# A retention layer on one core: prefix sums of the chunk states moved from VectorE to ScalarE and GpSimd, and the first pair's chunk products moved behind the last outputs

## What was changed

`state_sums` leaves VectorE. ScalarE copies the three chunk products of a pair out of PSUM in one pass (`chunk_states_evac`), and GpSimd adds them up in place (two additions per pair). The first pair's chunk products of sequence i + 1 are computed in turn i, behind `outputs(i, 2)`; for that all four value projections of i + 1, and its first key projection of pair 1, move into turn i too. The values of the last pair go to a second tile (`v_last`), which ScalarE copies into `v` at the start of the turn. `turn_states` of pairs 0 and 1 come later in TensorE's order, behind `turn_x2` and `hidden(b, 2)`, and `gn_moments(i, 0)` and `(i, 2)` come earlier. On VectorE `rotary(i, 1, 0)` goes ahead of `statistics_ln2`, and `result(b, 1)` ahead of `head_moments(i, 2)`. On ScalarE `x2_evac` goes ahead of `state_evac(i, 0)`, and `gelu(b, 2)` ahead of `state_evac(i, 1)`. The parts of the diff belong to the ring's list, the tiles, then GpSimd, ScalarE, TensorE and VectorE.

```diff
...
     turned = [[("k_t_ready", 2 * p + j, 2 * NP, 0) for j in range(2)] for p in range(NP)]
-    sums = [("state_sums", 3 * p + 2, 3 * NP, 0) for p in range(NP)]
+    sums = [("chunk_states_ready", p, NP, 0 if p else NEXT) for p in range(NP)]
     states = [("state_ready", p, NP, 0) for p in range(NP)]
...
     outs = [("att_ready", p, NP, 0) for p in range(NP)]
-    jobs = [value(2), value(3), rotary(1, 0)] + turned[0] + [rotary(1, 1), sums[0]]
-    jobs += scores[0] + [gate(0), states[0]] + [("x2_t_ready", c, 2, BACK) for c in range(2)] + [rotary(1, 2), rotary(1, 3), outs[0], sums[1]]
-    jobs += [hidden(0), rotary(2, 0), hidden(1), gate(1)] + turned[1] + [states[1], gn(0)]
-    jobs += [hidden(2), rotary(2, 1), hidden(3), ("emb_t_ready", 0, 1, NEXT)] + scores[1]
+    jobs = turned[0] + [rotary(1, 1)]
+    jobs += scores[0] + [gate(0)] + [("x2_t_ready", c, 2, BACK) for c in range(2)] + [states[0], rotary(1, 2), rotary(1, 3), outs[0], sums[1]]
+    jobs += [hidden(0), rotary(2, 0), hidden(1), gate(1)] + turned[1] + [gn(0)]
+    jobs += [hidden(2), states[1], rotary(2, 1), hidden(3), ("emb_t_ready", 0, 1, NEXT)] + scores[1]
     jobs += [gate(2)] + [("ln1_steps", 0, 4, NEXT)] + [hidden(4), rotary(2, 2), rotary(2, 3), outs[1], sums[2]]
     jobs += [hidden(5), ("norm_t_ready", 0, 1, NEXT), gn(1), rotary(0, 0, NEXT)] + turned[2]
-    jobs += [states[2], rotary(0, 1, NEXT)] + scores[2] + [rotary(0, 2, NEXT), rotary(0, 3, NEXT), outs[2], gn(2)]
-    jobs += [value(0, NEXT), value(1, NEXT)]
+    jobs += [states[2], rotary(0, 1, NEXT)] + scores[2] + [value(t, NEXT) for t in range(NT)] + [rotary(0, 2, NEXT), rotary(0, 3, NEXT), outs[2], sums[0], gn(2)]
+    jobs += [rotary(1, 0, NEXT)]
     while len(jobs) % RING:
...
+        v_last = sb("v_last", [P, NT, 2 * DV])
...
+        s_vlast = sem("v_last_pair_ready")
+        s_raw = sem("chunk_states_ready")
...
-                   "state_sums": s_sum, "state_ready": s_state, "probs_ready": s_prob, "att_ready": s_att,
+                   "chunk_states_ready": s_raw, "state_ready": s_state, "probs_ready": s_prob, "att_ready": s_att,
...
+            def state_sums(i, p):
+
+                pool.wait_ge(s_raw, NP * i + p + 1)
+                for c in range(1, NT - 1):
+                    if c > 1:
+                        pool.wait_ge(s_sum, 6 * i + 2 * p + c - 1)
+                    nc.gpsimd.tensor_tensor(sums[:, p % 2, c, :], sums[:, p % 2, c, :], sums[:, p % 2, c - 1, :], ALU.add)\
+                        .then_inc(s_sum, 1)
+
             def gather(b):
...
                 rotate(i, 1, 3)
+                state_sums(i, 1)
                 rotate(i, 2, 0)
...
                 rotate(i, 2, 3)
+                state_sums(i, 2)
                 rsqrt_gn(i, 1)
...
                     rotate(i + 1, 0, 3)
+                if has_next:
+                    state_sums(i + 1, 0)
                 rsqrt_gn(i, 2)
...
                 rotate(0, 0, e)
+            state_sums(0, 0)
             body(0, False, True)
...
                 if t == 0 and later(i):
+                    act.wait_ge(s_o, NP * (i - 1) + 2)
+                    act.wait_ge(s_vlast, i)
+                src, last = bank_of("v_ready", t), VC - 2 * DV
+                nc.scalar.activation(v[:, t, 0:last], src[:, 0:last], ACT.Copy)
+                nc.scalar.activation(v_last[:, t, :], src[:, last:VC], ACT.Copy).then_inc(s_v, 1)
+
+            def v_last_pair(i):
+                act.wait_ge(s_v, NT * (i + 1))
+                if later(i):
                     act.wait_ge(s_o, NP * i)
-                nc.scalar.activation(v[:, t, :], bank_of("v_ready", t)[:, 0:VC], ACT.Copy).then_inc(s_v, 1)
+                nc.scalar.activation(v[:, :, VC - 2 * DV:VC], v_last[:, :, :], ACT.Copy).then_inc(s_vlast, 1)
...
+            def chunk_states_evac(i, p):
+
+                if p == 2:
+                    act.wait_ge(s_sumT, NP * i + 1)
+                elif later(i):
+                    act.wait_ge(s_sumT, NP * i - (0 if p == 0 else 1))
+                act.wait_ge(s_kv, NP * i + p + 1)
+                nc.scalar.activation(sums[:, p % 2, :, :].rearrange("p c f -> p (c f)"),
+                                     bank_of("chunk_states_ready", p)[:, 0:(NT - 1) * P], ACT.Copy).then_inc(s_raw, 1)
+
             def state_evac(i, p):
...
-            def x2_norm(b):
-                if later(b):
-                    act.wait_ge(s_xc, 16 * b)
-                    act.wait_ge(s_x2T, 2 * b)
-                act.wait_ge(s_ln2, 10 * b + 10)
-                for t in range(NT):
+            def x2_norm(b, tiles=range(NT)):
+                if 0 in tiles:
+                    if later(b):
+                        act.wait_ge(s_xc, 16 * b)
+                        act.wait_ge(s_x2T, 2 * b)
+                    act.wait_ge(s_ln2, 10 * b + 10)
+                for t in tiles:
                     nc.scalar.activation(x2[:, t, :], hb[t // 2][:, (t % 2) * D:(t % 2 + 1) * D], ACT.Identity,
...
                 b = i - 1
+                v_last_pair(i)
                 keep_embeddings(i)
-                v_evac(i, 2)
-                v_evac(i, 3)
                 if has_back:
...
                 if has_back:
-                    x2_norm(b)
+                    x2_norm(b, (0, 1))
+                if has_back:
+                    x2_norm(b, (2, 3))
                 gate_tanh(i, 0)
+                if has_back:
+                    x2_evac(b)
                 state_evac(i, 0)
-                if has_back:
-                    x2_evac(b)
                 swap_halves(i, 1, 0)
                 att_evac(i, 0)
+                chunk_states_evac(i, 1)
                 swap_halves(i, 1, 1)
...
                 keys_evac(i, 1)
+                if has_back:
+                    gelu(b, 2)
                 state_evac(i, 1)
-                if has_back:
-                    gelu(b, 2)
                 if has_back:
...
                 att_evac(i, 1)
+                chunk_states_evac(i, 2)
                 swap_halves(i, 2, 1)
...
                 state_evac(i, 2)
+                if has_next:
+                    v_evac(i + 1, 0)
                 gn_apply(i, 1)
                 if has_next:
+                    for t in range(1, NT):
+                        v_evac(i + 1, t)
                     swap_halves(i + 1, 0, 0)
...
                 if has_next:
-                    v_evac(i + 1, 0)
-                if has_next:
-                    v_evac(i + 1, 1)
+                    chunk_states_evac(i + 1, 0)
...
                 swap_halves(0, 0, j)
-            v_evac(0, 0)
-            v_evac(0, 1)
+            for t in range(NT):
+                v_evac(0, t)
+            chunk_states_evac(0, 0)
             act.wait_ge(s_const, N_CONST)
...
-            def key_values(i, p):
+            def key_values(i, p, turn=0):
...
                     pe.wait_ge(s_v, NT * (i + 1))
-                o = take(pe, i, "state_sums", 3 * p + 2)
+                if p == 2:
+                    pe.wait_ge(s_vlast, i + 1)
+                o = take(pe, i - turn, "chunk_states_ready", p)
                 for c in range(NT - 1):
...
-                pe.wait_ge(s_sum, 9 * i + 3 * p + 3)
+                pe.wait_ge(s_sum, 6 * i + 2 * p + 2)
                 o = take(pe, i, "state_ready", p)
...
                 b = i - 1
-                project_v(i, 2)
-                project_v(i, 3)
-                project(i, 1, 0)
                 turn_keys(i, 0)
                 project(i, 1, 1)
-                key_values(i, 0)
                 scores(i, 0, 0)
...
                 project_gate(i, 0)
+                if has_back:
+                    turn_x2(b)
                 turn_states(i, 0)
-                if has_back:
-                    turn_x2(b)
                 project(i, 1, 2)
...
                 turn_keys(i, 1)
+                gn_moments(i, 0)
+                if has_back:
+                    hidden(b, 2)
                 turn_states(i, 1)
-                gn_moments(i, 0)
-                if has_back:
-                    hidden(b, 2)
                 project(i, 2, 1)
...
                 scores(i, 2, 1)
+                if has_next:
+                    for t in range(NT):
+                        project_v(i + 1, t, NEXT)
                 residual(i, 0)
...
                 outputs(i, 2)
+                if has_next:
+                    key_values(i + 1, 0, NEXT)
                 if has_back:
                     second_layer(b, 3)
+                gn_moments(i, 2)
                 out_project(i, 0, (0, 1))
-                gn_moments(i, 2)
-                if has_next:
-                    project_v(i + 1, 0, NEXT)
                 out_project(i, 1, (0, 1))
+                if has_next:
+                    project(i + 1, 1, 0, NEXT)
                 residual(i, 1)
...
                 out_project(i, 3, (0, 1))
-                if has_next:
-                    project_v(i + 1, 1, NEXT)
                 for t in range(NT):
...
                 project(0, 0, e, NEXT)
```

(53 more changed lines are left out.)

## What the kernel has to compute

```python
h = einsum("bsr,dr->bsd", embed_table[x], proj_up)            # 32 x 512 x 192
a = layernorm(h)
Q, K = xpos(a @ Wq, +1), xpos(a @ Wk, -1)                     # 6 heads of 128, rotary
V = a @ Wv                                                    # 6 heads of 64
s = einsum("bihd,bjhd->bhij", Q, K) * 128**-0.5 * decay_mask  # causal, per head
o = einsum("bhij,bjhv->bihv", s, V)
g = groupnorm_per_head(o) * gn_weight + gn_bias
h = h + (g * silu(a @ Wg)) @ Wo
c = layernorm(h)
h = h + concat(route_class_rows(c[:, :6]), gelu(c[:, 6:] @ fc1.T + fc1_b) @ fc2.T + fc2_b)
```

## Where the time went without the edit

| | |
|---|---|
| time, median of 3 runs | 1670.2 us (1668.38 to 1672.67) |
| the profiled execution: time, span | 1669.97 us, 1668.1 us |
| TensorE matmul (PE) busy | 1607.0 us, 96% |
| TensorE weight load (PEld) busy | 1447.9 us, 87% |
| VectorE (DVE) busy | 1360.9 us, 82% |
| ScalarE (ACT) busy | 883.0 us, 53% |
| GpSimd (POOL) busy | 736.9 us, 44% |
| mean granted clock of TensorE | 0.991 |
| chain that ended last | PE 85%, DVE 8%, issue 3%, ACT 3%, DMA 1% |

### Profiler output for the unedited kernel

The page is one execution under the profiler, slowest core; times in us unless marked ns, Lnnn a source line. Parts: engine busy times, 40 slices in busy tenths (PEclk is TensorE's granted clock), DMA queues, the critical chain, the costliest instruction groups (busy, mean ns, idle before and its releaser), DMA issues.

```text
span 1668.1 us, 38471 instructions
## 1 busy us (share of the span) xinstructions
PE 1607.0 (96%) x12676; PEld 1447.9 (87%) x12676; DVE 1360.9 (82%) x3105; ACT 883.0 (53%) x1618; POOL 736.9 (44%) x678
## 2 busy tenths in 40 slices
PE   6799999999999999999999999999999999999988
PEld 3689998888999888999988899988889998889877
DVE  2888888888888888888888888888888888888852
ACT  3455555555555555555565555556555555555533
POOL 1544445444444544444454444444444444444310
PEclk9899999999999999999999999999999999999999
DMA  8000000000000000000000000000000000000042
GB/s 224 4 5 13 12 10 8 13 8 13 13 11 11 8 13 8 13 13 10 12 8 9 12 13 13 10 13 8 8 13 13 13 10 8 13 8 13 10 131 80
DMA packets 45092, 34.40 MB, mean 21 GB/s; under 512 B 10320, under 2 KB 40976, under 8 KB 44880
## 3 DMA queue, kind: packets, MB, share of 16 engines
q1 hardware_dynamic: 40976, 29.94, 6.5%
q0 software_dynamic: 4096, 4.20, 1.4%
HBM read 21.24 MB, written 12.88 MB: 20 GB/s over the span
## 4 chain that ended last, share of the span: by engine, by line
PE 85%; DVE 8%; issue 3%; ACT 3%; DMA 1%; POOL 0%; ACTq 0%; DVEq 0%; POOLq 0%
PE resid L959 15%; PE ring L895 11%; PE resid L926 7%; PE ring L947 6%; PE ring L907 6%; PE ring L911 4%; PE ring L949 4%; PE ring L864 4%; PE ring L876 3%; PE ring L831 3%; PE ring L832 3%; PE ring L827 3%; PE ring L828 2%; PE ring L937 2%; DVE rot_c L1201 2%
## 5 line engine op out<-in xcount | busy, mean ns | idle before, releaser
L514 POOL TENSOR_TENSOR q_t<-rot_c,rot_s 128x512 f32<-128x512 f32 x192 | 245.1, 1277 | 273.6 <-DVE rot_s L1202 270.1
L514 POOL TENSOR_TENSOR kr<-rot_c,rot_s 128x512 f32<-128x512 f32 x192 | 243.9, 1277 | 229.3 <-DVE rot_s L1197 229.3
L959 PE MATMUL resid<-fc,hid 128*128 128x192 f32 x1536 | 271.1, 329 | 0.0
L959 PEld LDWEIGHTS resid<-fc,hid 128*128 128x128 f32 x1536 | 249.4, 190 | 8.1 <-issue 5.3
L674 ACT ACTIVATE hid<-ring,fc_b 128x512 f32<-128x512 f32 x192 | 132.1, 688 | 149.5 <-PE ring L949 146.0
L895 PE MATMUL ring<-q_t,k_t 128*128 128x128 f32 x1536 | 190.5, 277 | 0.0
L895 PEld LDWEIGHTS ring<-q_t,k_t 128*128 128x128 f32 x1536 | 179.3, 192 | 5.8 <-issue 5.5
L614 ACT ACTIVATE k_t<-ring 128x512 f32<-128x512 f32 x192 | 104.5, 598 | 146.8 <-PE ring L864 146.8
L947 PE MATMUL ring<-x_t,fc_hi 128*128 128x512 f32 x576 | 177.6, 417 | 1.4 <-DVE x_t L1292 1.4
L596 ACT ACTIVATE v<-ring 128x384 f32<-128x384 f32 x128 | 59.4, 490 | 189.0 <-PE ring L839 189.0
L1202 DVE TENSOR_TENSOR rot_s<-rot_s,sin_q 128x512 f32<-128x512 f32 x192 | 153.6, 800 | 0.0
(11 more groups left out here) (157 smaller groups left out, 3490.3 us busy)
## 6 DMA issues: line engine op xcount, KB each, us to landing
out<-res SPq DMA_DIRECT2D x32, 192.0 KB, 2.0
out<-res SPq DMA_DIRECT2D x32, 96.0 KB
out<-res SPq DMA_DIRECT2D x32, 91.5 KB
emb<-in_table,ids POOLq DMA_INDIRECT x128
sin_q<-in_sin_t SPq DMA_DIRECT2D x6, 256.0 KB, 7.1
sin_k<-in_sin_t SPq DMA_DIRECT2D x3, 512.0 KB, 6.8
sin_k<-in_ain_t SPq DMA_DIRECT2D x4, 384.0 KB, 5.1
sin_q<-in_ain_t SPq DMA_DIRECT2D x4, 384.0 KB, 6.7
```

The source lines that it names most:

```text
L514: nc.gpsimd.tensor_tensor(o, rot_c[:, n % 3, :], rot_s[:, n % 3, :], ALU.add).then_inc(s_rot, 1)
L959: last = mm(hb[t // 2][:, (t % 2) * D:(t % 2 + 1) * D], hid[:, m, t * P:(t + 1) * P], fc2[:, m, :], start=False, stop=m == NF - 1, skip_gr ...
```

## On the chip

The kernel now needs 5.5% more time.

The changed kernel takes 1761.85 us (median of 4 runs, 1757.75 to 1764.68) against 1669.42 us of the kernel before in the same comparison. The ratio is 1.0548, with a 95% interval of 1.052 to 1.0577: it is slower by about 92 us, in the direction that was forecast, and beyond the range.

A forecast was written before the change was run, and what follows sets the result against it. The prediction took TensorE to bound the kernel (busy 1607.0 of 1668.1 us). It summed 1.1 + 0.45, less about 0.1, to 1.45 us in 31 sequences: plus 45 us, 1715 us, range 1688 to 1752.

The forecast's parts named there:

- TensorE will stand 1.1 us at the turned x2: At the turned x2: about 3.7 us of work stays ahead, the second norm ends 4.84 us after the output projection.
- The shift may start beside a GpSimd addition: In the second norm's chain: a small VectorE operation in such a place took 1.23 us; once per sequence makes 1748 us.
- ScalarE's copy of the chunk products lengthens the wait at hidden 2: Second pair's copy, about 0.48 us, before the query-half swap delays the bank-freeing rotary; wait 0.56 becomes about 1.0 us.
- the term of 0.45: Added wait per sequence at hidden 2, from ScalarE's new copy delaying the rotary that frees its bank: 0.45 us.
- VectorE's freed operations end on no chain: On VectorE: the nine operations taken off it end on no chain; no gain entered the sum.
- Fewer switches save about 0.1 us a turn: A deduction in the sum: about 0.1 us less per sequence for fewer switches.
- The other side: Norm's chain shortens as much as TensorE arrives earlier, the 0.56 us wait goes: 1655 us; chance of faster 0.12.

## Review

### Why the prediction had the direction right and the size wrong

The main cause of the measured 92 us is that TensorE reaches the turned x2 (its transpose of the second norm's result) before the second norm is done, and stands there 1.84 us in every turn of the changed kernel. It has two parts. The projections and chunk products that were moved to the end of the turn before had covered the norm's chain, which runs from the output projection through VectorE, GpSimd and ScalarE; without them TensorE stands 0.79 us even with the collision removed. And the collision makes the chain about 1.05 us longer (5.67 us against 4.63 without it), since VectorE's shift on 128x4 elements takes 1.22 us instead of 0.16 beside a GpSimd addition. With two GpSimd instructions exchanged the shift took 0.16 us, the wait 0.79 us, and the kernel 1719.42 us, 53.7 us more than the kernel before in that comparison: 39 us of the 92 for the collision and the falls of the clock that came with it. With the moved work and VectorE's order put back as well, and the sums still on ScalarE and GpSimd, it took 1696.34 us: another 23 us for the uncovered wait. The last 31 us, down to the 1665.73 us of the kernel before in that comparison, are the price of the prefix sums on ScalarE and GpSimd and of their later places in the order; how this splits is in part read off the timelines and not shown by a run.

Point by point:

- *TensorE will stand 1.1 us at the turned x2, because the moved work stood between the output projection and the norm's end.* The mechanism was right. The term was mis-sized: 1.84 us, since the chain didn't keep its length of 4.84 us but grew to 5.67. Without the collision the wait was 0.79 us, within about 0.3 us of the forecast.
- *The shift may start beside a GpSimd addition; possible, but outside the sum.* This is the step that failed: the collision came in 31 of the 32 sequences. It was a matter of order, and the order is in the diff: VectorE's first rotary of pair 1 goes ahead of the statistics, so the addition's operands are ready long before, and on GpSimd it follows the power that releases the shift. Before, the addition had to wait for that rotary, and the shift got through first, as the timelines of VectorE and GpSimd of the kernel before show (no run puts VectorE's order back alone):

```profile
836.06 0.15 DVE L1285 SCALAR_TENSOR_TENSOR ln_nmr<-ln_mv,ln_rstd 128x4 f32<-128x4 f32 x1
```

```profile
836.39 2.51 POOL L514 TENSOR_TENSOR kr<-rot_c,rot_s 128x512 f32<-128x512 f32 x2 [0.47 <-DVE rot_s L1197]
```

  In the changed kernel the addition started at 829.64 and the shift at 829.71, and the shift ended with it; its median over 32 sequences was 1222 ns. The Trainium skill ("SBUF — State Buffer", section "SBUF: two separate sides") says that VectorE operations with two SBUF inputs and GpSimd operations that read SBUF share one port pair as an exclusive lock, that whichever starts first keeps it for its whole instruction, and that the other one blocks. The trace agrees: the shift has two SBUF inputs, the addition reads two SBUF tiles, and the shift began 0.07 us later than the addition and ended 0.02 us after it. The collision repeats in every turn because each turn sets the same order; it is not chance, and belonged in the sum with its 1.06 us. That would have brought the forecast from 1715 to 1748 us; the falls of the clock and the price of the sums make up the rest.
- *The fall of TensorE's clock* stood in no term. In seven turns of the changed kernel's loop, six of them four turns apart, the granted clock fell right after the wait of 1.84 us from full speed (2.4 GHz) to the lower level (1.2 GHz), 0.56 on the mean of 3.90 us, and cost 1.4 us: 10 us in all. With the wait at 0.79 us it fell in no turn of the loop. With the wait at 1.84 us and turns of 51.4 instead of 51.7 us it fell after this wait in three. So the falls go with the long wait, but most such waits brought none, nor did a single one of 2.68 us in the loop of the kernel before; what picks the turn stays open.
- *ScalarE's copy of the chunk products lengthens the wait at hidden 2 (the third product of the feed-forward part) from 0.56 to about 1.0 us.* The wait became 0.74 us, but not for that reason, and the stretch from the second gate product to hidden 2 is no longer than before (2.58 against 2.64 us). With ScalarE's swap of the query halves ahead of the copy this wait stayed at 0.74 us, while the stretch in front of the gate product lost 0.29 us. The copy did cost, one stall earlier, at the bank that the second gate product takes.
- *What the prediction left out of the sums' price* is their lateness. Turning the first pair's sums behind the turned x2, with the state copied behind the x2 copies, holds the first outputs 0.34 us, by the timelines; no run tests this alone. Turning the second pair's sums behind hidden 2 takes 0.3 us of work out of a wait that TensorE has anyway and puts it on TensorE's path, 0.34 us. Put back inside the wait, with the copy behind the swap, they wait 0.78 us for GpSimd, and the kernel still loses 25.4 us (1696.22 us), about 5 us less, with intervals that overlap. With the 0.29 us of the copy, and with 0.06 us saved between the second gate product and hidden 2, the sums cost 0.90 us a turn, twice the term of 0.45.
- *VectorE's freed operations end on no chain.* Nothing speaks against it: VectorE lost 52 us of work, and with the sums alone moved no stretch of TensorE's order got shorter by more than 0.06 us.
- *Fewer switches save about 0.1 us a turn.* No run tests this term alone. With the collision removed, the two stretches that the work was moved between are 0.07 us shorter together than with the work in its old place (3.17 + 35.36 us against 4.05 + 34.55).
- *The other side, a norm chain that shortens as much as TensorE comes earlier*, didn't happen: the chain hangs on the output projection, and even without the collision it was only 0.2 us shorter than before (4.63 against 4.84 us).

### What to carry to other kernels

Before work is moved away from in front of a consumer, add up the chain that this work was covering, from the event that starts the chain to the consumer; what is left uncovered becomes wait in every turn. Then look at which instructions will start side by side under the new order: a tiny VectorE operation with two SBUF inputs, started beside a GpSimd addition, took as long as the addition here (1.22 us instead of 0.16), and exchanging two GpSimd instructions gave back 39 us here. And work that sits inside another wait is nearly free; moved out of it to loosen its own dependence, it cost its full time here (0.34 us a turn).

### What the runs showed of the hardware beyond that

TensorE's granted clock fell after waits of 1.84 us in a loop where TensorE is otherwise hardly ever idle, and only in seven of 31 turns, six of them four turns apart; waits of 0.79 us in the same place left it at full speed. GpSimd took 1.00 us for two additions of 128x128, behind a ScalarE copy of 0.49 us; VectorE had been done with the same sums, copy included, in 0.91 us (0.29 + 0.62).
